# Eight experts of 448 middle features: chunks of 112 rows inside each expert, or seven chunks of 128 across two experts

## The diff under test

The middle features of two experts, 896, are packed in seven chunks of 128. The first three hold features of the first expert, the last three of the second, and the one in the middle holds 64 of each. A pair has 14 units, and the four pairs have 56. Chunks 0 to 3 of a pair lie in slot 0 and chunks 4 to 6 in slot 1. The middle ("mixed") chunk takes its up product from the unweighted input, and VectorE multiplies its Silu by a spread of both experts' weights (`selmix`, bank 7, 64 partitions for each expert), one spread for each half. So the spreads are 24 instead of 16. The loops of all engines are written out. The matrices of a slot come in one transfer, and the split parts take 512 columns more of the shared buffer, which moves three tiles of the last mixture.

```diff
-M2_CH, M2_ROWS = 4, 112
+M2_HID = 448
+PAIRS = E // 2
+PUNITS = 4 * M2_HID // P
...
-RING = 1408
+RING = 4 * 3 * P
...
+        selmix = sb("selmix", [P, PAIRS * P], BF16)
...
-        t_sg = A(23424, 2, HALF)
-        t_sh = A(24448, T)
+        t_sg = A(23936, 2, HALF)
+        t_sh = A(24960, T)
         t_c = A(0, SLOTS, T)
-        t_comb = A(25472, T)
+        t_comb = A(25984, T)
...
+        class Unit:
+            def __init__(self, n):
+                self.n, self.p = n, n % 2
+                self.pair, self.at = n // PUNITS, n % PUNITS
+                chunk = self.at // 2
+                self.mixed = chunk == 3
+                self.slot = int(chunk > 3)
+                self.first = chunk == 4 * self.slot
+                self.expert = 2 * self.pair + self.slot
+                self.chunk, self.chunks = chunk - 4 * self.slot, 4 - self.slot
+                self.spreads = 2 + 6 * self.pair
+        LASTU = PAIRS * PUNITS - 1
+        ALLU = [Unit(n) for n in range(LASTU + 1)]
+        def prepared(u):
+            if u.at in (0, 2):
+                return 2 * u.pair + 1, u.at // 2
+            if u.at in (8, 10) and u.pair < PAIRS - 1:
+                return 2 * u.pair + 2, (u.at - 8) // 2
+            return None
+        def pair_tensor(pe):
+            wait = waits(pe, "m2")
+            mm = nc.tensor.matmul
+            pe.wait_ge(S("filled"), 7)
+            for p in range(2):
+                mm(bank(p), zeros[:, 0:P], zeros[:, :], start=True, stop=False, skip_group_check=True)
+            def spread(e, p):
+                if e > 0:
+                    wait("_xwl", 2 * e + p)
+                if e > 0 and e % 2 == 0 and p == 0:
+                    wait("_hid", PUNITS * (e // 2 - 1) + 8)
+                mm(bank(spread_bank(e, p)), sel8[:, e * P:(e + 1) * P], half(m_wT, p), start=True, stop=True).then_inc(R("m2", "_spread"), 1)
+            def spread_mixed(u, p):
+                if p == 0:
+                    wait("_xwl", 2 * u.expert + 4)
+                else:
+                    wait("_hid", PUNITS * u.pair + 7)
+                mm(bank(7), selmix[:, u.pair * P:(u.pair + 1) * P], half(m_wT, p), start=True, stop=True).then_inc(R("m2", "_spread"), 1)
+            def weights(u, kind):
+                at = (kind * u.chunks + u.chunk) * P
+                return m_wh[:, u.slot, at:at + P], m_wl[:, u.slot, at:at + P]
+            def gate(u):
+                if u.first and u.p == 0:
+                    wait("_split", u.expert + 1)
+                if u.n >= 1:
+                    wait("_silu", u.n)
+                mm3(bank(2), *weights(u, 0), half(m_xh, u.p), half(m_xl, u.p), True, True).then_inc(R("m2", "_gate"), 1)
+            def up(u):
+                if u.first:
+                    wait("_xwl", 2 * u.expert + u.p + 1)
+                x = (m_xh, m_xl) if u.mixed else (m_xwh[:, u.slot], m_xwl[:, u.slot])
+                mm3(bank(3 + u.n % 4), *weights(u, 1), half(x[0], u.p), half(x[1], u.p), True, True).then_inc(R("m2", "_up"), 1)
+            def down(u):
+                wait("_hl", u.n + 1)
+                final = u.n >= LASTU - 1
+                mm3(bank(u.p), *weights(u, 2), m_hh[:, u.p], m_hl[:, u.p], False, final).then_inc(S("y_ready") if final else R("m2", "_down"), 1)
+            wait("_xl", 2)
+            gate(ALLU[0])
+            wait("_wT", 1)
+            for p in range(2):
+                spread(0, p)
+            fill(6, 5)
+            up(ALLU[0])
+            gate(ALLU[1])
+            up(ALLU[1])
+            for u in ALLU:
+                if prepared(u):
+                    spread(*prepared(u))
+                if u.at in (4, 6):
+                    spread_mixed(u if u.at == 6 else ALLU[u.n], (u.at - 4) // 2)
+                if u.n + 2 <= LASTU:
+                    gate(ALLU[u.n + 2])
+                    up(ALLU[u.n + 2])
+                down(u)
+        def pair_scalar(act):
+            wait = waits(act, "m2")
+            def silu(u):
+                wait("_gate", u.n + 1)
+                nc.scalar.activation(m_sg[:, u.p], bank(2), ACT.Silu).then_inc(R("m2", "_silu"), 1)
+            def weighted_high(e, p):
+                wait("_xw", 2 * e + p + 1)
+                nc.scalar.activation(half(m_xwh[:, e % 2], p), bank(spread_bank(e, p)), ACT.Copy).then_inc(R("m2", "_xwh"), 1)
+            def high(u):
+                hidden_high(act, "m2", u.n, u.p, P, 3 + u.n % 4)
+            nc.scalar.preload_act_table(ACT.Silu)
+            silu(ALLU[0])
+            for p in range(2):
+                weighted_high(0, p)
+            high(ALLU[0])
+            silu(ALLU[1])
+            for u in ALLU:
+                if u.n + 1 <= LASTU:
+                    wait("_down", u.n)
+                    high(ALLU[u.n + 1])
+                if u.n + 2 <= LASTU:
+                    silu(ALLU[u.n + 2])
+                if prepared(u):
+                    weighted_high(*prepared(u))
+            log_tables()
+        def pair_vector(dve, src):
+            wait = waits(dve, "m2")
+            def weighted(e, p, spreads):
+                wait("_spread", spreads)
+                weights = bank(spread_bank(e, p))
+                nc.vector.tensor_tensor(weights, half(src, p), weights, ALU.mult).then_inc(R("m2", "_xw"), 1)
+            def weighted_low(e, p):
+                wait("_xwh", 2 * e + p + 1)
+                nc.vector.tensor_tensor(half(m_xwl[:, e % 2], p), bank(spread_bank(e, p)), half(m_xwh[:, e % 2], p), ALU.subtract).then_inc(R("m2", "_xwl"), 1)
+            def hidden(u):
+                wait("_silu", u.n + 1)
+                if u.mixed:
+                    wait("_spread", u.spreads + 3 + u.p)
+                    nc.vector.tensor_tensor(m_sg[:, u.p], m_sg[:, u.p], bank(7), ALU.mult).then_inc(S("m2_mixed"), 1)
+                    dve.wait_ge(S("m2_mixed"), 2 * u.pair + u.p + 1)
+                wait("_up", u.n + 1)
+                nc.vector.tensor_tensor(bank(3 + u.n % 4), m_sg[:, u.p], bank(3 + u.n % 4), ALU.mult).then_inc(R("m2", "_hid"), 1)
+            def low(u):
+                hidden_low(dve, "m2", u.n, u.p, P, 3 + u.n % 4)
+            for p in range(2):
+                weighted(0, p, p + 1)
+            for p in range(2):
+                weighted_low(0, p)
+            hidden(ALLU[0])
+            for u in ALLU:
+                if u.n + 1 <= LASTU:
+                    hidden(ALLU[u.n + 1])
+                if prepared(u):
+                    e, p = prepared(u)
+                    weighted(e, p, u.spreads + (1 if u.at < 8 else 5) + p)
+                low(u)
+                if u.n >= 1 and prepared(ALLU[u.n - 1]):
+                    weighted_low(*prepared(ALLU[u.n - 1]))
+        def pair_gpsimd(pool, src, ready):
+            areas = [[(P, slice(0, 3 * (4 - slot) * P))] for slot in range(2)]
+            def split(i, slot):
+                waits(pool, "m2")(f"_load{slot}", 16 * i + 16)
+                split_weights(pool, "m2", slot, areas[slot], 2 * i + slot)
+            ready()
+            split(0, 0)
+            nc.gpsimd.memset(m_parts[:, :, :], 0.0).then_inc(R("m2", "_pad"), 1)
+            input_low(pool, nc.gpsimd, "m2", src)
+            waits(pool, "m2")("_parts", 3)
+            split(0, 1)
+            for i in range(1, PAIRS):
+                for slot in range(2):
+                    waits(pool, "m2")("_down", PUNITS * (i - 1) + 8 + 6 * slot)
+                    split(i, slot)
+        def pair_load(sp):
+            for i in range(PAIRS):
+                for slot in range(2):
+                    if i > 0:
+                        waits(sp, "m2")("_split", 2 * i + slot - 1)
+                    lo, n = 12 * P * slot, 3 * (4 - slot) * P
+                    sp.dma_start(ring[:, slot, 0:n], m2_in[i, :, lo:lo + n]).then_inc(R("m2", f"_load{slot}"), 16)
...
-            mix_tensor(pe, "m2", M2_CH, M2_ROWS)
+            pair_tensor(pe)
...
-            mix_scalar(act, "m2", M2_CH, M2_ROWS)
+            pair_scalar(act)
...
-            mix_vector(dve, "m2", m_x2, M2_CH, M2_ROWS)
+            pair_vector(dve, m_x2)
...
-            mix_gpsimd(pool, "m2", m_x2, M2_CH, M2_ROWS, lambda: pool.wait_ge(S("f2_attn"), 2))
+            pair_gpsimd(pool, m_x2, lambda: pool.wait_ge(S("f2_attn"), 2))
...
+    selmix = np.zeros((P, PAIRS, 2, P // 2), np.float32)
+    for e in range(E):
+        selmix[3 * e:3 * e + 3, e // 2, e % 2] = 1
```

More of the change, by code:

```diff
@@ L84, with program @@
 PARTS_COLS = 4 * RING + 6 * T + 4 * HALF
-def program(nc, xT_in, ctxT_in, ctx_in, mask_in, pack_in, sel8_in, sel160_in, rows3_in, caus_in, identb_in,
-            m0_up_in, m0_down_in, m2_up_in, m2_down_in, m3_in, out):
+def program(nc, xT_in, ctxT_in, ctx_in, mask_in, pack_in, sel8_in, selmix_in, sel160_in, rows3_in, caus_in, identb_in,
+            m0_up_in, m0_down_in, m2_in, m3_in, out):
     ctx = ExitStack()
@@ L426, in credited @@
                 eng.sem_inc(S(name), CREDIT.get(name, 1))
-        WAVES, UNITS = 2 * B, (E * 2 * M0_CH, E * 2 * M2_CH)
```

(22 more changed lines are left out.)

## What the kernel has to compute

```python
def _L2_ffn_ref(x, ...):          # M = 448, E = 8, TOPK = 2
    ...
    h = _rmsnorm(x, ln2_w)
    logits = h @ router_w
    probs = jax.nn.softmax(logits, axis=-1)
    topv, topi = jax.lax.top_k(probs, TOPK)
    topv = topv / jnp.sum(topv, axis=-1, keepdims=True)
    weights = jnp.sum(jax.nn.one_hot(topi, E, dtype=h.dtype) * topv[..., None], axis=-2)
    gate = jnp.einsum('bsd,edm->bsem', h, w_gate)
    up = jnp.einsum('bsd,edm->bsem', h, w_up)
    act = jax.nn.silu(gate) * up * weights[..., None]
    moe = jnp.einsum('bsem,emd->bsd', act, w_down)
    return x + moe
```

## Baseline

| what | before |
|---|---|
| time, median of 3 | 1041.76 us (1040.39 to 1047.69) |
| time of the profiled execution | 1040.44 us |
| its span | 1038.6 us |
| TensorE busy in 600 to 735 us | 134.25 of 135 us, granted clock 1.00 |
| busy in 624 to 641 us: PE, VectorE, ScalarE, GpSimd | 17.00, 12.21, 10.21, 6.05 us |
| GpSimd, high part, 128x896 and 112x512 | 1679 and 1162 ns |
| GpSimd, low part, 128x896 and 112x512 | 2114 and 1346 ns |

### Its profile

The page is one execution under the profiler, slowest core; times in us unless marked ns, Lnnn a source line. Parts: engine busy times, 40 slices in busy tenths (PEclk is TensorE's granted clock), DMA queues, the critical chain, the costliest instruction groups (busy, mean ns, idle before and its releaser), DMA issues.

```text
span 1038.6 us, 15787 instructions
## 1 busy us (share of the span) xinstructions
PE 965.0 (93%) x5405; PEld 610.3 (59%) x5405; DVE 747.4 (72%) x1196; ACT 622.7 (60%) x1054; POOL 198.8 (19%) x151
## 2 busy tenths in 40 slices
PE   9899889998898979898998899999898999999997
PEld 5567546665355435465455477777345777777775
DVE  4566537776787586695686677776547888888897
ACT  5356525555555544665554455555476778888887
POOL 0111032321000000000100523331310333433340
PEclk9999999999999999999999999999999999999999
DMA  9000000110000000000000100101103138888872
GB/s 354 1 1 0 1 15 32 45 53 1 1 2 1 1 1 0 1 2 1 2 2 2 54 27 27 54 0 41 41 1 92 51 92 229 228 219 223 225 219 82
DMA packets 20244, 62.87 MB, mean 61 GB/s; under 512 B 3424, under 2 KB 4832, under 8 KB 19936
## 3 DMA queue, kind: packets, MB, share of 16 engines
q1 hardware_dynamic: 20192, 62.17, 20.6%
HBM read 61.11 MB, written 1.05 MB: 60 GB/s over the span
## 4 chain that ended last, share of the span: by engine, by line
PE 71%; DVE 17%; ACT 9%; issue 2%; DVEq 0%; POOL 0%; ACTq 0%; POOLq 0%
PE ps L662 14%; PE ps L664 13%; PE ps L663 13%; PE ps L511 3%; PE ps L503 3%; PE ps L205 2%; PE ps L528 2%; PE ps L522 2%; ACT arena L1423 2%; ACT rstd L223 2%; ACT rstd L226 1%; DVE arena L635 1%; PE ps L1062 1%; PE ps L1113 1%; DVE arena L639 1%
## 5 line engine op out<-in xcount | busy, mean ns | idle before, releaser
L662 PE MATMUL ps<-parts 128*128 128x512 f32 (+2 forms) x608 | 261.5, 430 | 8.8 <-DVE parts L876 4.0
L664 PE MATMUL ps<-parts 128*128 128x512 f32 (+2 forms) x608 | 239.3, 394 | 0.0
L663 PE MATMUL ps<-parts 128*128 128x512 f32 (+2 forms) x608 | 238.9, 393 | 0.0
L692 ACT ACTIVATE parts<-ps 128x512 fp32r<-128x512 f32 (+1 forms) x256 | 153.2, 598 | 113.2 <-DVE ps L881 71.2
L696 DVE TENSOR_TENSOR parts<-ps,parts 128x512 fp32r<-128x512 f32 (+1 forms) x256 | 174.9, 683 | 5.1 <-ACT parts L692 4.6
L662 PEld LDWEIGHTS ps<-parts 128*128 128x128 f32 (+2 forms) x608 | 112.8, 186 | 75.3 <-DVE ps L1986 25.1
L680 POOL TENSOR_TENSOR parts<-ring,zeros 128x1024 fp32r<-128x1024 f32 (+4 forms) x52 | 73.2, 1421 | 414.1 <-PE ps L664 276.6
L664 PEld LDWEIGHTS ps<-parts 128*128 128x128 f32 (+2 forms) x608 | 112.4, 185 | 28.2
L663 PEld LDWEIGHTS ps<-parts 128*128 128x128 f32 (+2 forms) x608 | 113.0, 186 | 18.7
L881 DVE TENSOR_TENSOR ps<-arena,ps 112x512 f32<-112x512 f32 (+1 forms) x96 | 66.8, 696 | 54.4 <-PE ps L664 52.1
L1986 DVE TENSOR_TENSOR ps<-ps,arena 128x512 f32<-128x512 f32 x128 | 89.5, 700 | 19.2 <-DVE parts L696 11.7
(11 more groups left out here) (357 smaller groups left out, 1287.4 us busy)
## 6 DMA issues: line engine op xcount, KB each, us to landing
arena<-m_comb SPq DMA_DIRECT2D x128, 256.0 KB, 4.1
ring<-m_in SPq DMA_DIRECT2D x20, 512.0 KB, 5.0
ring<-m_up_in SPq DMA_DIRECT2D x8, 448.0 KB, 3.4
pack<-pack_in SPq DMA_DIRECT2D x1, 2058.5 KB, 10.6
ring<-m_up_in SPq DMA_DIRECT2D x8, 256.0 KB, 2.6
ring<-m_down_in SPq DMA_DIRECT2D x8, 224.0 KB, 3.4
pack<-pack_in SPq DMA_DIRECT2D x1, 1149.5 KB, 13.7
ring<-m_down_in SPq DMA_DIRECT2D x8, 128.0 KB, 2.5
```

The lines of the kernel that those rows point to most:

```text
L662: nc.tensor.matmul(dst, w_high, x_high, start=start, stop=False, skip_group_check=True)
L663: nc.tensor.matmul(dst, w_high, x_low, start=False, stop=False, skip_group_check=True)
L664: return nc.tensor.matmul(dst, w_low, x_high, start=False, stop=stop, skip_group_check=True)
L692: nc.scalar.activation(m_hh[0:rows, p], ps[0:rows, src, :], ACT.Copy).then_inc(R(t, "_hh"), 1)
```

## On the chip

Change in run time: -0.92%.

The changed kernel takes 1032.33 us (median of 10, 1030.99 to 1039.2); the kernel before, measured again beside it, 1041.7 us (1040.39 to 1047.69). The ratio is 0.9908, 95% interval 0.9884 to 0.9932.

The account below looks back on a forecast made before the run. The prediction took TensorE to set the pace where the change acts: -16.7 us for removed units, +1.9 for spreads and +4.8 for stalls gave -10.0 us, so 1032 us, range 1027 to 1038.

Parts of the forecast that it names:

- TensorE as the bound: In the second mixture TensorE sets the pace, with a unit's hidden product beginning every 2.09 us, nine matmul slots of 0.23 us.
- Eight units fewer: In the mixture, 8 of 64 units go at 2.09 us each, saving 16.7 us, all on the path.
- The columns set a slot, not its rows: For the mixture's matmuls on TensorE, 128 rows instead of 112 were to cost the same.
- Eight more spreads: On TensorE, eight added spreads at 0.23 us each were to cost 1.9 us.
- The mixed units were to stall TensorE: VectorE's extra product: about 0.25 us lost in the first half, 0.9 in the second; 1.2 per pair, 4.8 in all.
- The forecast's own terms for the second half: Spread to VectorE's start 0.42 us, two products of 0.70, low part 0.68, against TensorE's 1.4 us; stall about 0.9 us.
- The second half was to wait for its spread: Its bank frees only after the first half's product, and the spread queues on TensorE behind the down of unit 5.
- GpSimd's bigger split: GpSimd's split, about 6.5 us, was still to fit in the four units, over 8 us, that it has.
- The strongest way to a slower kernel: Mixed units throw gate, Silu and VectorE out of step, written-out code adds gaps: 5 us or more per pair, about 1054 us.

## Looking back

### Why the prediction was right, and where one step missed

The main cause of the measured gain: the mixture is bound by TensorE, and the packing takes away eight of 64 units at 2.04 to 2.09 us each, 16.3 us. The length of the mixture, from its first hidden product (Silu of the gate times the up product) to its last, went from 137.8 to 127.1 us. It splits into four terms, each the difference between the profiles of two kernels:

| what | run against run | us |
|---|---|---|
| 128 rows instead of 112, 64 units | 137.8 to 135.7 | -2.1 |
| 56 units instead of 64, mixing left out | 135.7 to 119.4 | -16.3 |
| eight mixed spreads | 119.4 to 121.6 | +2.2 |
| VectorE's extra product and its waits | 121.6 to 127.1 | +5.5 |
| sum | 137.8 to 127.1 | -10.7 |

The second term also holds the larger transfers and splits and the written-out loops. With the loops of TensorE, ScalarE and VectorE written out and nothing else changed, the mixture moved by 0.1 us (137.74 against 137.84).

- The forecast took TensorE as the bound, with one unit every 2.09 us: right. In the packed kernel with the mixing left out, TensorE was busy for 80.00 of 80 us between 620 and 700 us.
- Eight units fewer were to save 16.7 us: right, measured 16.3 at the shorter unit.
- "The columns set a slot, not its rows, so 128 rows instead of 112 cost the same": this step missed. With the 448 features padded to 512 and everything else as before, a unit takes 2.04 us and not 2.09, so the widening itself saved 2.1 us. The weight load of 128 columns is the longer one (188 ns against 176), and the down matmuls, whose weights have 112 rows and 128 columns, had the longer load and the longer slot, so the duration of the load does not explain the shorter slot; what does was not tried. The Trainium skill, page "TensorE: Matmul & The Clock Gate", section "Wait — 56ns, not 53.3ns?", gives 215.7 ns from start to start for 512 columns at full clock; by this case's traces it is 227 ns (2.04 us over nine) with full weights and 232 ns (2.09 over nine) with 112, and the measurement decides.
- Eight more spreads were to cost 1.9 us: measured 2.2 us, with the spreads kept and only VectorE's extra product left out. The interval between hidden products that holds a mixed spread grew by 0.25 us and the one behind it by 0.02 us (2.29 and 2.06 against 2.04), more than a slot of 0.23.
- The mixed units were to stall TensorE for 0.25 us in the first half of the tokens and 0.9 us in the second, 4.8 us for the four pairs: the mechanism was right and the sum a little small, 5.5 us measured. The forecast's own terms for the second half, 0.42 + 0.70 + 0.70 + 0.68 us against 1.4 us of work on TensorE, leave 1.1 us; 0.9 comes out when the spread's own slot of 0.23 is taken off too. In the trace of the first pair the down's first matmul came 0.14 us and 0.95 us later than a slot behind the one before it, so the first half was put too high. Behind a stall the second matmul comes 0.34 us later and not 0.23, so each stall costs another 0.11 us, which was not in the forecast. That makes 0.25 + 1.06 = 1.3 us per pair where 1.2 was put.
- The second half was to wait for its spread, which stands in TensorE's queue behind the down product of an earlier unit: right, and shown. With that spread put ahead of the down and released by the first half's weighting, the interval fell from 3.37 to 2.63 us and the mixture by 2.9 us.
- GpSimd's bigger split was to fit, at about 6.5 us: right. It took 6.3 us (616.06 to 622.40), and without the mixing, the intervals at the change of slot are 2.04 us.
- In the mixture -10.0 us was forecast and -10.7 measured. The terms are not as close as the sum: the widening (-2.1 us) missed one way and the other three (0.4, 0.3 and 0.7 us) the other way, so part of the agreement is luck. The medians moved by -9.4 us, with an interval of -12.1 to -7.1 us, which holds both numbers. At the same mean granted clock of 0.987 five executions of the kernel after took 1030.99 to 1031.63 us and three of the kernel before, measured beside the experiments, 1041.00 to 1041.41 us. In the profiled executions the part ahead of the mixture was 4.1 us longer, with a granted clock of 0.97 and not 0.99. The part behind it was 1.5 us longer, although TensorE had half its clock for 6.8 us there in both (one stretch of 6.8 us, or two of 3.4, and about 1 us at the very end); the cause of that stays open. Whether the written-out loops have a share stays open too. With the loops of three engines written out and nothing else changed, the kernel took 1.0038 of the time (1.0015 to 1.0062), with only TensorE's written out 0.9985 (0.9957 to 1.0013).

The strongest way to a slower kernel, units out of step and gaps from the written-out code that cost 5 us per pair, did not happen. The stalls came to 1.3 us per pair. In three of the four pairs the hidden products of the two units behind a mixed chunk followed after 1.91 us and not 2.04: VectorE made up its delay at once.

### What to carry to other kernels

Where one engine is busy all the time, count its units: packing the contraction so that fewer units of full size remain saves one unit's time for each that goes (here 16.3 us for eight). The price of the packing is what it puts on the chain between two engines. It can be read from the slack before the consumer: here VectorE's part was ready 0.54 us before TensorE needed it, 0.70 us of work was added, and in the first half TensorE's next matmul came 0.14 us late. When such a chain needs a small matmul, put it in the queue where its operand is ready, ahead of larger work that nobody waits for yet, and release it by the first instruction that frees its bank: here the two together were worth 2.9 of 5.5 us. When spans differ by several us through the granted clock, compare the length of the stage that was changed and not the spans: three kernels with the same 64 units had mixtures of 137.84, 137.74 and 137.85 us and spans of 1038.6, 1045.3 and 1044.8 us.

### What the runs showed of the hardware

- Matmuls of 512 columns with 128x128 weights follow each other every 0.227 us, those with 112 rows or 112 columns both every 0.232 us, though the load of 112 columns is shorter (176 ns against 188). Over 64 units that was 2.1 us. The cause was not tried.
- After TensorE has waited, the second matmul starts 0.34 us behind the first (612.95 to 613.29, and 609.58 to 609.92), the following ones 0.23 us. In the stalls looked at, a wait cost 0.11 us more than itself.
- The spans of one kernel vary with the stretches at half clock. In the eight profiles of this study, the first such stretch behind the mixture began 19 to 22 us after the last hidden product, in a part where TensorE works in bursts, and was about 3.4 or about 6.8 us long. In the profile of the kernel before TensorE was busy for 2.12 of the 5 us before that stretch. A pair of matmuls that took 1.12 us just before the stretch took 2.07 us in it (in the profile of the kernel after). The ten times of the kernel before spread from 1040.39 to 1047.69 us. The Trainium skill, page "TensorE: Matmul & The Clock Gate", section "What's actually happening", says that the clock is set by how busy the engine has lately been, and that the moment varies from run to run. The traces agree in the moment, which moved within those 19 to 22 us for the same instructions.
